# Attention: the second half of each step takes scores first and the mask behind them, and the argument matmul moves behind the value product

**Profiler page.** The page is one execution under the profiler, slowest core; times in us unless marked ns, Lnnn a source line. Parts: engine busy times, 40 slices in busy tenths (PEclk is TensorE's granted clock), DMA queues, the critical chain, the costliest instruction groups (busy, mean ns, idle before and its releaser), DMA issues.

```text
span 933.1 us, 17914 instructions
## 1 busy us (share of the span) xinstructions
PE 762.4 (82%) x5188; PEld 335.5 (36%) x5189; DVE 540.2 (58%) x1199; ACT 535.0 (57%) x705; POOL 490.0 (53%) x384
## 2 busy tenths in 40 slices
PE   5679999999999999999999958624988778887800
PEld 2311222222222222222222206523877667776700
DVE  5586776777777677767776217694333233333357
ACT  4616877878787777877787675422323233333315
POOL 3653646455554645455464605055656566676562
PEclk8957999999999999999999988555999899999955
DMA  5733652222222232222222123200111111112144
GB/s 177 241 106 125 239 167 63 77 71 64 73 61 74 58 80 65 67 71 63 74 58 68 30 64 101 64 0 23 42 42 45 42 42 42 42 48 39 38 143 135
DMA packets 56124, 72.85 MB, mean 78 GB/s; under 512 B 14010, under 2 KB 37050, under 8 KB 55706
## 3 DMA queue, kind: packets, MB, share of 16 engines
q1 hardware_dynamic: 50106, 60.48, 22.7%
q0 software_dynamic: 5120, 10.50, 4.3%
q10 hardware_dynamic: 864, 1.45, 0.5%
HBM read 36.77 MB, written 18.58 MB: 59 GB/s over the span
## 4 chain that ended last, share of the span: by engine, by line
PE 57%; DVE 14%; issue 9%; DMA 9%; POOL 5%; ACT 3%; SPq 2%; DVEq 0%; ACTq 0%; POOLq 0%
PE bank L483 14%; PE bank L505 12%; PE bank L509 10%; PE bank L628 7%; DVE neg_max L1016 6%; DMA v_all<-first_norm,arena 5%; PE bank L641 4%; PE bank L421 4%; POOL v_all L903 3%; PE bank L429 2%; DVE wgate L1236 2%; POOL expert_rows L920 2%; DVE arena L1167 1%; PE bank L613 1%; ACT arena L768 1%
## 5 line engine op out<-in xcount | busy, mean ns | idle before, releaser
L1016 DVE TENSOR_REDUCE neg_max<-bank 128x1 f32<-128x512 f32 x512 | 324.2, 684 | 138.9 <-PE bank L421 130.9
L736 ACT ACTIVATE arena<-bank 128x1024 f32<-128x1024 f32 x256 | 262.3, 1025 | 123.2 <-PE bank L509 120.0
L421 PE MATMUL bank<-arena 48*128 48x512 bf16 x512 | 183.5, 401 | 8.4 <-DVE neg_max L1016 3.3
L847 POOL TENSOR_TENSOR l_buf<-e_buf,l_buf 128x1024 f32<-128x1024 f32 x32 | 75.3, 2354 | 203.7 <-ACT e_buf L701 203.7
L505 PE MATMUL bank<-mask,fold 128*64 128x512 f16 x1024 | 161.1, 395 | 1.7 <-DMA arena<-m_parts 1.7
L509 PE MATMUL bank<-arena 50*128 50x512 bf16 x512 | 155.8, 385 | 0.0
L628 PE MATMUL bank<-e_buf,arena 128*128 128x256 f16 x960 | 124.1, 282 | 20.6 <-DVE e_buf L1201 10.5
L483 PE MATMUL bank<-arena,v_cur 128*9 128x512 f32 x1024 | 133.9, 594 | 4.8 <-ACT o_sb L749 1.2
L1207 DVE SCALAR_TENSOR_TENSOR mask<-bank,mask 128x512 f32<-128x512 f32 x80 | 55.3, 691 | 132.6 <-ACT mask L801 132.6
L920 POOL DMA_INDIRECT expert_rows<-l_buf,arena x80 | 79.2, 990 | 69.8 <-ACT l_buf L793 51.1
L628 PEld LDWEIGHTS bank<-e_buf,arena 128*128 x960 | 94.0, 101 | 40.0 <-issue 27.2
(11 more groups left out here) (178 smaller groups left out, 735.0 us busy)
## 6 DMA issues: line engine op xcount, KB each, us to landing
mask<-arena SPq DMA_DIRECT2D x128, 128.0 KB, 2.3
arena<-qk_parts SPq DMA_DIRECT2D x62, 96.0 KB
wup<-expert_rows SPq DMA_DIRECT2D x16, 256.0 KB, 3.2
arena<-qk_parts SPq DMA_DIRECT2D x62, 64.0 KB
qk_parts<-arena SPq DMA_DIRECT2D x4, 768.0 KB, 4.0
qk_parts<-wup SPq DMA_DIRECT2D x4, 768.0 KB, 5.9
head_outputs<-o_sb SPq DMA_DIRECT2D x128, 18.0 KB
arena<-qk_parts SPq DMA_DIRECT2D x66, 32.0 KB
```

The source lines that it names most:

```text
L421: mm(sm[c % 2], qs[r][0:MROW, b * L + c * P:b * L + (c + 1) * P], ks[r][0:MROW, b * L:(b + 1) * L], start=True, stop=True).then_inc(S["sm_ ...
L736: A(probs[kc][:, half * 1024:(half + 1) * 1024], st[half][:], ACT.Exp, scale=TPMS).then_inc(S["exp_done"], 1)
L847: nc.gpsimd.tensor_tensor(l_buf[:], e_buf[par][:], l_buf[:], ALU.subtract).then_inc(S["mask_sub"], 1)
L1016: V.tensor_reduce(neg_max[:, r, c16:c16 + 1], sm[c16 % 2], AX.X, ALU.max, negate=True).then_inc(S["sm_done"], 1)
```

**Old kernel.**

| what | value |
|---|---|
| time, median of 3 runs | 939.83 us |
| the profiled execution's own time | 934.91 us |
| its span | 933.1 us |
| TensorE busy | 762.4 us (82%) |
| VectorE, ScalarE, GpSimd busy | 58%, 57%, 53% |
| one attention unit, from step 2's first mask matmul (349.68 us) to the next unit's (364.58 us) | 14.90 us |
| in this unit busy: TensorE, VectorE, ScalarE, GpSimd | 14.61, 10.58, 11.76, 7.62 us |
| granted TensorE clock in this unit | 1.00 |
| first mask matmuls of the steps in it | 349.68, 353.50, 356.81, 360.64, 364.58 us |
| weight loads of line 421 waiting for line 1016, from 150 to 570 us | 38.0 us, 99 times, 0.5 at most |

**Computes.**

```python
Q = (x @ Wq + bq).reshape(B, L, nh, hd).transpose(0, 2, 1, 3)      # B 8, L 512, nh 16, hd 8
K = (x @ Wk + bk).reshape(B, L, nh, hd).transpose(0, 2, 1, 3)
V = (x @ Wv + bv).reshape(B, L, nh, hd).transpose(0, 2, 1, 3)
val = sin(pq) * cos(pk) + sin(pk) * cos(pz) + sin(pz) * cos(pq) - t
mask = sigmoid(val / (temperature + 1e-06))
scores = einsum('bhqd,bhkd->bhqk', Q, K) / sqrt(hd)
scores = scores + TPMS_WEIGHT * log(mask + 1e-06)[None]
attn = softmax(scores, axis=-1)
out = einsum('bhqk,bhkd->bhqd', attn, V)
```

**Patch.** In the second half the two score matmuls open the tile, and the four mask matmuls behind them close it and release the exponential. The two raw score chunks stay with the score matmuls, so they come ahead of the mask matmuls as well. The argument matmul moves from the end of the step to the place between the value product and the second half. The number of matmuls and their sizes stay.

```diff
+            def add_mask(half, r, kc, first):
+
+                for i in range(2):
+                    for a in range(2):
+                        last = mm(st[half][64 * a:64 * a + 64, i * L:(i + 1) * L], fold[:],
+                                  mk[r // 2][:, a, kc, :], start=first, stop=not first)
+                if not first:
+                    last.then_inc(S["st_ready"], 1)
+
+            def scores(half, r, r2, kc, u, last_s, first):
+
+                for i in range(2):
+                    b = 2 * half + i
+                    last = mm(st[half][:, i * L:(i + 1) * L], ks[r][:, b * L + kc * P:b * L + (kc + 1) * P],
+                              qs[r][:, b * L:(b + 1) * L], start=first, stop=not first)
+                    if i == 1 and not first:
+                        last.then_inc(S["st_ready"], 1)
+                    if not last_s:
+                        s_chunk(r2, kc, b, 16 * (u + 2) + 4 * kc + b)
+
...
-                        for half in range(2):
-                            wait(pe, S["exp_done"], 2 * n + half - 1)
...
-                            if half:
-                                continue
...
+                        wait(pe, S["exp_done"], 2 * n - 1)
+                        add_mask(0, r, kc, True)
+                        scores(0, r, r2, kc, u, last_s, False)
+                        if kc == 0 and not (peeled and u == NU - 1):
+                            wait(pe, S["val_used"], 6 + 2 * u) if not (peeled and u > NU - 4) else None
+                            turn_max((r + 1) % 4, u + 1)
+                        if not (peeled and n < 2):
...
+                            sums((((pr // 2) % 2), pr % 2), pn, n - 2, 4 * g + pr)
                         if kc in (1, 2) and not (peeled and u + 3 >= NU):
...
                             mask_arg(((r + 3) // 2) % 2, 2 * ((r + 3) % 2) + kc - 1)
+                        wait(pe, S["exp_done"], 2 * n)
+                        scores(1, r, r2, kc, u, last_s, True)
+                        add_mask(1, r, kc, False)
```

More of the change, by code:

```diff
@@ new lines, in attend @@
+                        wait(pe, S["exp_done"], 2 * n - 1)
[5 more added lines that the diff above has]
+                        if not (peeled and n < 2):
+                            pn = (kc + 2) % 4
+                            pr = r if kc >= 2 else r - 1
+                            if pn == 0 and pr % 2 == 0:
+                                pe.wait_ge(S["v_cur_ready"], 2 * g + (pr // 2) + 1)
+                            sums((((pr // 2) % 2), pr % 2), pn, n - 2, 4 * g + pr)
```

**After the run.** Change in run time: -3.0%.

The changed kernel takes 910.61 us, the median of 4 runs (905.6 to 914.49); the kernel before took 938.69 us beside it (4 runs). The ratio is 0.9702, 95% interval 0.9635 to 0.9769. The profiled execution took 905.6 us, its span is 903.8 us instead of 933.1.

A forecast was written before the change was run, and what follows sets the result against it. TensorE was taken to bound the kernel, busy 14.61 of a unit's 14.90 us. About 0.6 us less waiting a unit, some 18 us over 30 units, plus perhaps a few from fewer switches, gave 918 us, range 903 to 932.

The forecast's parts named there:

- the row-maximum waits: TensorE's waits in first halves for VectorE to free a raw chunk's tile; forecast to shrink to 0.1 to 0.2 us a unit.
- the wait of step 2's value product for ScalarE's copy: In step 2, TensorE's value product waits for ScalarE's copy; forecast to grow from 0.34 to 0.65 us.
- about 0.6 us less of waits: Net per attention unit: waits forecast to fall from 1.43 to 0.75 to 0.85 us, some 18 us over 30 units.
- one switch fewer between mask and score matmuls: On TensorE, each step has one change of matmul kind fewer; forecast to give perhaps a few more us.
- VectorE's wait only moves to the second half: Slower case: second-half chunks wait instead, copy's wait grows 0.31 us, 9 us over 30 units, 949 us; slower by over 0.5%: 0.05.

**Why the prediction was right, and which term was too small.**

The main cause of the 28.1 us (938.69 to 910.61) is the spacing of the raw score chunks, the matmuls into two small tiles out of which VectorE takes the row maxima. In the old order VectorE had not freed a chunk's tile when TensorE wanted it for the first half's second chunk, and TensorE stood still: 1.07 us in a unit of attention (four steps, 0 to 3, of two halves each; 14.90 us), and 0.08 us in the changed kernel, whose unit takes 13.89. With the order turned alone, the argument matmul left at the end of the step, the kernel took 903.36 us, ratio 0.9643 (0.9603 to 0.9683). With the old order kept, and each maximum taken over half the columns so that VectorE frees the tiles sooner, it took 904.00 us. Two ways of removing the same wait reach about the same time, though the first also joins some of the mask matmuls into longer groups and has a unit 0.14 us shorter. With each maximum over half the columns in both kernels, the change is worth 1.8 us (904.00 to 902.23): without VectorE's waits it has almost nothing to gain. With the argument's move alone it took 955.66 us, slower than before. The new order is the gain, and the argument's move is none.

Point by point:

- That the row-maximum waits would shrink, from 0.47, 0.47 and 0.15 us in the steps 0, 1 and 3, to 0.1 or 0.2 us a unit in all: right. In the three steps 0.02 to 0.03 us are left, and taking half of each maximum in the changed kernel shortened the unit by 0.12 us more.
- That the wait of step 2's value product for ScalarE's copy of the finished sums, which follows step 1's second exponential, would grow to 0.65 us: right in kind, 0.78 us measured (0.33 before). That exponential was reckoned to start 0.1 us after step 2's first mask matmul, which is 0.45 us ahead of its first score; it starts 0.32 us ahead, and was 0.77 us ahead before the change. The 0.13 us between are the miss. When the copy was taken ahead of that exponential, the unit fell from 13.89 to 13.14 us and the time to 887.01 us. So this wait, which the change had more than doubled, sets the end of the changed kernel.
- That a unit would have about 0.6 us less of waits: nearly right. 1.41 us of waits in first halves became 0.86, 0.55 us less. In 5 of 25 units, among them the one whose steps are tabled with the result, up to 0.10 us more comes in within step 3's group of eight mask matmuls (1.08 us to the next score there instead of 0.99); its cause stays open.
- That one switch fewer between mask and score matmuls may give "a few more" us: this is the term that was too small. Eight mask matmuls in one group take 0.99 us to the next scores, two groups of four 1.10: 0.11 us a step and 0.44 a unit, some 13 us over 30 units. It is nearly as large as the net of all waits, and with it the sum comes out: 0.55 and 0.44 against 1.01 us between the median units (14.90 and 13.89). The prediction gave 18 us to the waits and left about 4 of its 22 to this; the measured 28.1 us are more than that sum, and the 910.61 us lie inside its range (903 to 932). The trace of the kernel before held the price: a group of four mask matmuls, two pairs side by side, takes 0.55 us to the next scores, though a score matmul with its chunk, also side by side, follows the pair before it after 0.22.
- That the kernel ends slower if VectorE's wait only moves to the second half: it did not move. The second half's chunks start 0.23 us apart in the changed kernel, without a wait.

The Trainium skill, in "TensorEngine Tiling (Array Packing)", section Tiling Modes, says that a change of the tiling mode drains TensorE. The trace agrees as far as it goes: the order with one change fewer saves 0.11 us a step. That a drain is what costs it was not isolated by a run here; the weight load of the scores, 94 ns, stands at the same place.

The two parts don't add up (-33.3 and +19.0 against -28.1 us). In the old order the argument matmul gave VectorE 0.31 us ahead of the next step's chunks, and its move brought the full wait into each step. In the new order the chunks have two mask groups ahead of them and need no such cushion; there the move only makes the copy's wait longer (0.35 to 0.78 us) and joins two more mask groups (0.11 us each), a net loss of 0.2 us a unit. By the times this small loss is not settled, as the intervals overlap.

TensorE was at 14.61 of 14.90 us busy in the unit before, while 1.41 us of it were waits. The Trainium skill, in "Trainium Kernel Development and Optimization", section Performance Expectations, calls matmul busy time a bad metric for how close a kernel is to its roofline, as matmuls are pipelined. This trace agrees: the same matmuls fit into 13.14 us with the copy first.

**What to carry to other kernels.**

Where one engine feeds two small buffers that another engine empties, look at the spacing of the feeds within the period, not at the emptier's share of time: VectorE was busy 10.58 of 14.90 us and still held TensorE up 1.09 us, and moving other work between the feeds cured it. Read such waits from start times of the same sequence in its disturbed and undisturbed form, and count the changes between kinds of matmul as work with a price. When work is taken from behind a producer, ask which later chain it had been giving a head start; here the next gain was one reordered copy.

**What was not expected of the hardware.**

- The end of a group of mask matmuls, full-height ones, costs 0.11 us ahead of the next kind: two groups of four take 0.55 us each, ahead of scores and of the argument matmul alike, one of eight 0.99, also within one kernel. The change from the value product to scores costs no more than that to mask matmuls did (0.98 us from its start in both).
- Half the columns don't halve a maximum on VectorE: 684 ns for 512 columns, 420 ns for 256.
- The mean granted clock differs between executions of one kernel: from 0.905 to 0.884 in the four runs of the changed kernel, which took from 905.6 to 914.49 us in the same order. In the unit shown, within attention, it was 1.00, the upper level (2.4 GHz). Differences of a few us are read better from the unit than from the time.
